# Graph network: TensorE's index lists as 2-byte numbers, register waits without masks

## The diff under test

The two lists that TensorE loads its registers from, `item_at` and `ring`, are stored as unsigned 2-byte integers in place of 4-byte ones. The three waits that take a count from them lose the `& COUNTS` (0xFFFF). No other list changes; ScalarE's list `end_of` was 2-byte already, its list `ends` stays 4-byte.

```diff
 pair_counts_stage, TensorE
                         pe.wait_ge(made, i * BODY + u + FOUR)
-                        pe.wait_ge(freed, (table[DOZEN + u % DOZEN // FOUR] & COUNTS))
+                        pe.wait_ge(freed, table[DOZEN + u % DOZEN // FOUR])
 adjacency
-        q.item_at = c.sb("item_at", [P, ITEMS // DOZEN, ROW], I32)
+        q.item_at = c.sb("item_at", [P, ITEMS // DOZEN, ROW], U16)
 typed_sum_stage, TensorE
                     if v % GROUP == 0:
-                        pe.wait_ge(landed, (ring[2 * OCTET + v // GROUP] & COUNTS))
+                        pe.wait_ge(landed, ring[2 * OCTET + v // GROUP])
                     if v % SLOTS == 0:
-                        pe.wait_ge(freed, (ring[2 * OCTET + OCTET // GROUP + v // SLOTS] & COUNTS))
+                        pe.wait_ge(freed, ring[2 * OCTET + OCTET // GROUP + v // SLOTS])
 gnn_kernel
-            k.ring = late.sb("ring", [P, 2 * C // OCTET, RING_ROW], I32)
+            k.ring = late.sb("ring", [P, 2 * C // OCTET, RING_ROW], U16)
```

## The computation

```python
# L0 (two ARMA layers), L1 (GCN), L3 (neighbour sum): sums over edges by destination
agg = segment_sum(h[src] * norm[:, None], dst, n)

# L2 (RGCN, two layers): sums by destination, type and direction
seg  = concatenate([edge_type * n + src, (edge_type + R) * n + dst])
srcs = concatenate([dst, src])
for l in range(2):
    agg = segment_sum(output[srcs], seg, 2 * R * n).reshape(2 * R, n, -1)
    hidden = output @ W[-1] + b[-1]
    for r in range(R):
        for inv in (0, 1):
            s = r + R * inv
            hidden = 2.0 * (hidden + agg[s] @ W[s] + count[s] * b[s]) / cnt[s]
    output = relu(hidden) if l == 0 else hidden
x = layernorm(x + output)
```

## The kernel as it stood

| | |
|---|---|
| median of 3 runs (lowest to highest) | 5483.45 us (5474.74 to 5487.94) |
| the profiled execution, and its span | 5484.63 us, 5483.3 us |
| TensorE (PE) busy | 3780.8 us, 69% |
| VectorE (DVE) busy | 2429.9 us, 44% |
| GpSimd (POOL) busy | 2042.6 us, 37% |
| ScalarE (ACT) busy | 927.8 us, 17% |
| TensorE's typed-sum matmuls, idle before them | 1015.3 us in 3328 instructions, 679.7 us, of which 664.1 "issue" |

### Its profile

The page is one execution under the profiler, slowest core; times in us unless marked ns, Lnnn a source line. Parts: engine busy times, 40 slices in busy tenths (PEclk is TensorE's granted clock), DMA queues, the critical chain, the costliest instruction groups (busy, mean ns, idle before and its releaser), DMA issues. The chain is left out here.

```text
span 5483.3 us, 59076 instructions
## 1 busy us (share of the span) xinstructions
PE 3780.8 (69%) x16873; PEld 2400.2 (44%) x16874; DVE 2429.9 (44%) x3839; ACT 927.8 (17%) x2615; POOL 2042.6 (37%) x2229
## 2 busy tenths in 40 slices
PE   5969776989999899998854555555675334433459
PEld 2535423565444455555424445444552323332345
DVE  7979896057877411123433333233443312211231
ACT  3938474220000411112000000000000000000011
POOL 0000021036665010110244665666424566666611
PEclk8979898999999999998865555555576655555579
DMA  3000057268887362654441111111124111111105
GB/s 124 0 1 0 0 196 235 79 219 269 270 269 230 125 220 104 219 186 154 159 153 51 46 45 37 44 45 46 30 102 151 54 46 46 44 46 46 47 11 178
DMA packets 168584, 593.26 MB, mean 108 GB/s; under 512 B 47568, under 2 KB 59441, under 8 KB 168060
## 3 DMA queue, kind: packets, MB, share of 16 engines
q0 software_dynamic: 97200, 308.78, 17.9%
q1 hardware_dynamic: 70854, 282.16, 14.4%
q10 hardware_dynamic: 390, 0.60, 0.0%
HBM read 445.10 MB, written 146.27 MB: 108 GB/s over the span
## 5 line engine op out<-in xcount | busy, mean ns | idle before, releaser
L2201 PE MATMUL ps_sum_rgcn<-gathered_rgcn,select_sum_rgcn 128*128 x3328 | 1015.3, 447 | 679.7 <-issue 664.1
L2201 PEld LDWEIGHTS ps_sum_rgcn<-gathered_rgcn,select_sum_rgcn 128*128 128x128 f32 x3328 | 781.3, 311 | 764.4 <-issue 762.7
L2119 POOL DMA_INDIRECT gathered_rgcn<-by_dst,row x782 | 739.4, 946 | 421.9 <-issue 216.5
L2119 POOL DMA_INDIRECT gathered_rgcn<-by_src,row x574 | 542.7, 946 | 419.1 <-issue 157.9
L726 PE MATMUL ps_sum_arma<-gathered_sum_arma,select_sum_arma 128*128 128x384 f32 x1664 | 567.3, 494 | 51.2 <-DMA gathered_sum_arma<-arma,other 28.3
L712 POOL DMA_INDIRECT gathered_sum_arma<-arma,other x416 | 394.6, 948 | 437.3 <-POOLq L790 223.5
L1691 PE MATMUL ps_sum_arma<-pair_counts_sum_arma,parts_sum_arma 128*128 128x448 f16 x2625 | 519.4, 354 | 5.1 <-DMA pair_counts_sum_arma<-pairs 5.1
L2277 DVE TENSOR_TENSOR select_sum_rgcn<-one_hot_sum_rgcn,ps_coef_sum_rgcn 128x2048 f32<-128x2048 bf16 x52 | 118.9, 2287 | 803.9 <-PE ps_sum_rgcn L2201 459.2
L2128 PE MATMUL ps_turn_sum_rgcn<-ident,one_hot_sum_rgcn 128*128 128x128 bf16 x832 | 247.5, 305 | 326.7 <-issue 315.7
L726 PEld LDWEIGHTS ps_sum_arma<-gathered_sum_arma,select_sum_arma 128*128 128x128 f32 x1664 | 305.1, 190 | 313.2 <-issue 105.0
L760 DVE TENSOR_TENSOR acc_arma_end<-acc_arma_end,ps_sum_arma 128x768 f32 x416 | 397.0, 954 | 98.7 <-PE ps_sum_arma L726 69.2
(11 more groups left out here) (457 smaller groups left out, 5276.5 us busy)
## 6 DMA issues: line engine op xcount, KB each, us to landing
pair_counts_sum_arma<-pairs SPq DMA_DIRECT2D x125, 800.0 KB, 4.4
by_src<-rows_rgcn_tables SPq DMA_DIRECT2D x50, 576.0 KB
by_dst<-rows_rgcn_tables SPq DMA_DIRECT2D x50, 576.0 KB
exact<-whole_pairs SPq DMA_DIRECT2D x25, 800.0 KB, 3.4
pairs<-whole_pairs POOLq DMA_DIRECT2D x25, 800.0 KB, 5.2
pair_counts_sum_x<-pairs SPq DMA_DIRECT2D x25, 800.0 KB, 5.6
pair_counts_sum_gcn<-pairs SPq DMA_DIRECT2D x25, 800.0 KB, 4.4
air_counts_sum_neighbour<-pairs SPq DMA_DIRECT2D x25, 800.0 KB, 4.4
```

The costliest lines, as they stand in the source:

```text
L2119: nc.gpsimd.indirect_dma_start(got[:, n % PLACES, :], None, table, bass.IndirectOffsetOnAxis(ap=o.row[:, n % C:n % C + 1], axis=0)).then_i ...
L2201: nc.tensor.matmul(ps[:, bass.ds(slot, P)], select[:, parity, u, :], rows[:, bass.ds(place, D)], start=False, stop=False, skip_group_check ...
```

## On the chip

New time over old: 1.0333, so slower.

The changed kernel takes 5678.88 us (median of 8 runs) against 5490.09 us for the kernel before in the same runs: a ratio of 1.0333, 95% interval 1.0309 to 1.0357, in which the quotient of the two medians, 1.0344, lies too.

A forecast was written before the change was run, and what follows sets the result against it. The prediction took TensorE's instruction queue to bound the layer-0 typed sums and nearly bound layer 1's and the pair counts. Adding 135, 130 and 100 us, 5483 + 365 = 5848, it forecast 5850 us, range 5700 to 6000.

The forecast's parts named there:

- The direction: Whole kernel: slower by over 0.2%, chance 0.90.
- the price of a load: TensorE's list loads: accesses of about 250 ns, four 4-byte values from a 16-byte-aligned row, one value otherwise.
- the pair counts: Pair counts: a dozen's load takes 3.8 us in place of 1.1; +135 us, within +85 to +180 by clock.
- The masks: Waits on TensorE: masks removed at 32 ns each, saving about 42 us over ring rows and 5 us over dozens.
- +130: Layer-0 typed sums: half the loads grow by 3.4 us, +175, less 21 for masks and some overlap.
- +100: Layer-1 typed sums: of the same +154, only +100 counted because GpSimd's gathers share the bound.
- the prediction's sum of 365: Whole kernel: total added time, from pair counts +135, layer-0 typed sums +130 and layer-1 typed sums +100.

## Afterwards

### Why the prediction was wrong

The direction and the price of a load were right; the time, 5850 us with 5700 as its lower end, was not: 5679 us was measured. The main cause of the measured loss is the dearer load of a list row into TensorE's registers in the pair counts. The 16 values that a dozen items need take 3.78 us at least from 2-byte rows and 1.10 from 4-byte ones, and the stage went from 205.6 to 343.9 us, 138 of the 192 us between the profiled spans. With 4-byte rows shifted by 4 bytes, which load as slowly, the stage took 354 us.

- The price per load was read right from ScalarE's rows: the times fit values that go one by one at about 0.24 us, and four at a time only from a 16-byte-aligned row of 4-byte values. The typed sums' 22-value rows (ring rows) took 5.2 us at the median in 2-byte form, and 1.85 as 4-byte rows that all start on a 16-byte step. 4-byte rows shifted by 4 bytes took 5.2 us too, and that kernel, masks kept, was slower by 4.3%; with the masks put back the 2-byte lists were slower by 4.2%. So where a row lies does to 4-byte numbers all that the 2-byte lists do. The Trainium skill's page "Runtime: NRT & Kernel Launch", section "Instruction fetch mechanics", puts a register load at about 200 ns per register even in bulk. The dear rows lie near that (5190 / 22 = 236 ns); the aligned rows, at 1102 / 16 = 69 ns, do not, and there the measurement decides.
- The pair counts were forecast at +135 us and gave +138. The reasons held: TensorE's own idle time ("issue") ahead of the matmuls rose from 0.2 to 125.5 us, VectorE no longer sets the pace, and the granted clock fell from 0.93 to 0.78. That the figure is so close is partly luck: it is the middle of +85 to +180, whose ends stand for two clocks, and the clock came out between them.
- The masks were put at 47 us (1392 masks at 32 ns are 45); putting them back cost about 50, some 20 either way. The size was right; the place, by one trace of each kernel, was not: of 35 us in the stages, 25 were in layer 1.
- The step that failed is the two terms of the typed sums of the two RGCN layers, "+130" us for layer 0 and "+100" for layer 1. They measured +45 and +14 (+47 and +39 with the masks put back, so the masks explain little of the shortfall). The prediction took TensorE's busy time and loads, which nearly filled layer 0, for a bound by TensorE alone, and GpSimd's gathers of table rows for a mere second pace in layer 1. It put at nothing what the gathers do to TensorE's queue, and a wait that stood in the trace: in layer 0 TensorE waited 139 us for VectorE's copies of the turned one-hots.
- What stands in its place: time that the gathers cost TensorE anyway. With the gathers left out beyond the first 128 of a layer, layers 0 and 1 took 850 and 618 us in place of 1119 and 1044, and the change then cost 166 and 107 us there, 406 us in all: near the prediction's sum of 365, in a kernel that it was not made for. With those gathers sent to a tile that nobody reads, TensorE got through 21 of layer 1's 104 octets (8 items each) in 850 us although it waited for none of that data.
- How the added load is swallowed differs by layer, as the traces read. In layer 1 TensorE's queue falls to 0.7 us per instruction some 11 to 18 us after a pause of GpSimd, and most slow stretches end in the next pause, when GpSimd's 128 places for gathered rows are full; instructions of over 0.6 us went from 356 of 2020 to 155 of 1402 with the change, and to 286 of 2020 with the masks put back. In layer 0 TensorE, held up by its loads, then waited 99 us for VectorE in place of 139. Aligning all 4-byte ring rows shows the same from the other side: 331 us less of loads brought about 57, and layer 0's wait for VectorE rose to 214.

What stays open is how a gather slows TensorE's queue and the exchange of signals between TensorE and VectorE: through GpSimd's own work, the transfers that it starts, or something that both share. No run separates these.

### What to carry to other kernels

Keep lists that an engine loads into registers as 4-byte numbers, with each row on a 16-byte step; here a narrower list cost about three times as much per load to save masks of 32 ns. Before adding up queue time as loss, look at the durations of queue instructions in place: where a 32 ns mask takes 700 ns, something else sets the pace, and a gain or loss there was mostly swallowed in this kernel. Look also at what the engine waits for ahead of the work: in one typed sum a wait for another engine shrank by 41 us as the loads grew.

### What was not expected of the hardware

While GpSimd issues gathers back to back, every 1.25 us, TensorE's queue has stretches of some 20 us at 0.7 us per instruction; with all but the first 128 gathers of a layer left out they all but vanish (13 slow instructions in layer 1 in place of 356), and the whole kernel before takes 4806.51 us. In layer 0 a copy by VectorE came 8.6 us after the matmuls that it waits for had ended by the trace, and summed over the layer's 100 such copies this lateness is 273 us, against 5 without those gathers. A register load starting 4 bytes off a 16-byte step costs nearly three times the aligned one (5.2 against 1.85 us for 22 values).
